# A graph layer kernel: its first unit of adj by banks, small loads later

**Profile.** One profiled execution on the slowest core, in us unless ns is written; L12 is line 12 of the kernel. 1 busy time (PEld: TensorE's weight loads), 2 busy tenths in 40 slices (PEclk: granted clock), 3 DMA queues, 4 the chain that ended last, 5 costly groups with the idle time before them and its releaser, 6 DMA issues.

```text
span 561.2 us, 6481 instructions
## 1 busy us (share of the span) xinstructions
PE 540.6 (96%) x2432; PEld 447.8 (80%) x2432; DVE 496.2 (88%) x455; ACT 434.7 (77%) x402; POOL 40.2 (7%) x24
## 2 busy tenths in 40 slices
PE   2999999999999999999999999999999999999992
PEld 2888888888888888888888888888888888888881
DVE  3889899899898899888888888998999999998795
ACT  4878777878887967777777777879888978878646
POOL 0000000000000000500000000222022021020022
PEclk9999999999999999999999999999999999999997
DMA  8999999999999999999999999989999999994013
GB/s 284 424 419 420 422 420 417 423 419 420 420 420 421 422 420 422 422 420 420 422 419 417 420 419 421 361 322 337 374 394 415 402 370 378 399 364 196 0 39 113
DMA packets 30847, 208.19 MB, mean 371 GB/s; under 512 B 3680, under 2 KB 3936, under 8 KB 5984
## 3 DMA queue, kind: packets, MB, share of 16 engines
q1 hardware_dynamic: 30240, 207.63, 91.3%
q10 hardware_dynamic: 576, 0.15, 0.1%
HBM read 205.67 MB, written 2.10 MB: 370 GB/s over the span
## 4 chain that ended last, share of the span: by engine, by line
PE 92%; DVE 2%; issue 1%; POOL 1%; DMA 1%; ACT 1%; POOLq 0%; ACTq 0%; SPq 0%; DVEq 0%
PE bank L344 20%; PE bank L338 20%; PE bank L335 20%; PE bank L298 10%; PE bank L301 10%; PE bank L305 10%; PE bank L353 1%; POOL rstd L405 1%; DMA raw<-in_adj_dram 1%; DVE stats L446 1%; DVE moments L449 0%; ACT high L184 0%; PE bank L316 0%; PE bank L317 0%; PE bank L320 0%
## 5 line engine op out<-in xcount | busy, mean ns | idle before, releaser
L421 DVE TENSOR_TENSOR low<-raw,high 128x2048 fp32r<-128x2048 f32 x192 | 436.6, 2289 | 48.4 <-PE bank L344 20.0
L187 ACT ACTIVATE high<-raw 128x2048 fp32r<-128x2048 f32 x128 | 243.2, 1915 | 61.3 <-PE bank L344 59.6
L184 ACT ACTIVATE high<-raw 128x2048 fp32r<-128x2048 f32 x64 | 122.9, 1921 | 36.4 <-DMA raw<-in_adj_dram 36.4
L344 PE MATMUL bank<-low,stat_high 128*128 128x512 f32 x512 | 138.4, 392 | 0.0
L335 PE MATMUL bank<-high,stat_low 128*128 128x512 f32 x512 | 137.2, 390 | 0.0
L338 PE MATMUL bank<-high,stat_high 128*128 128x512 f32 x512 | 136.9, 389 | 0.0
L338 PEld LDWEIGHTS bank<-high,stat_high 128*128 128x128 f32 x512 | 96.1, 188 | 20.1
L335 PEld LDWEIGHTS bank<-high,stat_low 128*128 128x128 f32 x512 | 95.9, 188 | 20.0
L344 PEld LDWEIGHTS bank<-low,stat_high 128*128 128x128 f32 x512 | 95.0, 188 | 18.9
L298 PE MATMUL bank<-high,stat_low 128*128 128x512 f32 x248 | 67.6, 395 | 10.1 <-ACT high L184 10.1
L301 PE MATMUL bank<-high,stat_high 128*128 128x512 f32 x248 | 67.1, 393 | 0.0
(11 more groups left out here) (39 smaller groups left out, 123.9 us busy)
## 6 DMA issues: line engine op xcount, KB each, us to landing
raw<-in_adj_t_dram SPq DMA_DIRECT2D x128, 1024.0 KB, 8.4
raw<-in_adj_dram SPq DMA_DIRECT2D x64, 1024.0 KB, 21.2
nodes<-in_x_dram SPq DMA_DIRECT2D x8, 256.0 KB, 21.1
nodes<-in_x_dram SPq DMA_DIRECT2D x2, 1024.0 KB, 9.5
out_dram<-nodes SPq DMA_DIRECT2D x8, 256.0 KB, 2.1
w_t_sb<-in_w_t_dram ACTq DMA_DIRECT2D x1, 64.0 KB, 9.2
bias_row<-in_b_dram ACTq DMA_DIRECT2D x1, 64.0 KB, 10.3
evals_sb<-in_evals_dram ACTq DMA_DIRECT2D x1, 16.0 KB, 3.7
```

Of the source, the lines that this page charges most:

```text
L184: act.activation(high[u % HIGHS][:, :], raw[u % RAWS][:, :], ACT.Copy, accum_out=row_parts[:, tile:tile + 1, h]).then_inc(high_ready, 1)
L187: act.activation(high[u % HIGHS][:, :], raw[u % RAWS][:, :], ACT.Copy).then_inc(high_ready, 1)
L344: mm = pe.matmul(psum[k][:, :], s_high[:, m, :], a_low[:, cols], start=False, stop=(g == GROUPS - 1 and m == GROUP - 1))
L421: dve.tensor_tensor(low[u % LOWS][:, :], raw[u % RAWS][:, :], high[u % HIGHS][:, :].bitcast(fp32), ALU.subtract).then_inc(low_ready, 1)
```

**Starting point.**

| what | value |
|---|---|
| time, median of 3 runs | 562.15 us (562.08 to 563.08) |
| time of the profiled execution | 563.05 us |
| its span | 561.2 us |
| TensorE matmul busy | 540.6 us (96%) |
| VectorE busy | 496.2 us (88%) |
| ScalarE busy | 434.7 us (77%) |
| GpSimd busy | 40.2 us (7%) |
| read from and written to memory | 370 GB/s over the span |

**Computes.**

```python
# x: 4096 x 128, adj: 4096 x 4096, float32
def L0(x, evals, evecs, t):
    x_spec = einsum('nk,nc->kc', evecs, x)
    coefs = exp(-evals * clip(t[0], 1e-08, None))[:, None]
    return einsum('nk,kc->nc', evecs, coefs * x_spec)

def L1(x, adj, W, b):
    d = power(adj.sum(axis=1), -0.5)        # inf becomes 0
    return (d[:, None] * adj * d[None, :]) @ x @ W.T + b

x = layernorm(x + L0(x, evals, adj, t))
x = layernorm(x + L1(x, adj, W, b))
```

**Change tried.** Unit 0 is loaded as four pieces of 128x512 with a semaphore each, split piece by piece, and multiplied in a function of its own, bank by bank. The first tile of x is loaded and split alone, from ScalarE's queue; the other three tiles of the group follow unit 1. The next groups of x are issued two units later than before. The four small inputs move to SyncE's queue, behind unit 9, and what is computed from evals and t moves to units 14 and 15. The row sum of the first half tile now comes in four parts, which VectorE adds in two small operations in the second pass.

```diff
@@ sync: the order of the loads
-            load_x(0)
-            for u in range(UNITS):
-                if u < PASS and u % BANKS == 2 and u // BANKS + 1 < GROUPS:
+            for q in range(HALF_BANKS):
+                cols = slice(q * BANK, (q + 1) * BANK)
+                sp.dma_start(raw[0][:, cols], adj[0:P, cols]).then_inc(first_raw_loaded[q], 16)
+            load(1)
+            sp.dma_start(nodes[:, 1:GROUP, :], x[:, C:GROUP * C].rearrange("p (m c) -> p m c", m=GROUP - 1))\
+                .then_inc(x_loaded[0], 16)
+            for u in range(2, UNITS):
+                if u < PASS and u % BANKS == 4 and u // BANKS + 1 < GROUPS:
                     load_x(u // BANKS + 1)
+                if u == RAWS:
+                    sp.dma_start(evals_sb[:, :], evals).then_inc(small_loaded, 16)
+                    sp.dma_start(t_sb[:, :], t.partition_broadcast(P)).then_inc(small_loaded, 16)
+                    sp.dma_start(w_t_sb[:, :], w_t).then_inc(weights_loaded, 16)
+                    sp.dma_start(bias_row[:, :], b.partition_broadcast(P)).then_inc(weights_loaded, 16)
...
@@ scalar
-            act.dma_start(evals_sb[:, :], evals).then_inc(small_loaded, 16)
-            act.dma_start(t_sb[:, :], t.partition_broadcast(P)).then_inc(small_loaded, 16)
-            act.dma_start(w_t_sb[:, :], w_t).then_inc(weights_loaded, 16)
-            act.dma_start(bias_row[:, :], b.partition_broadcast(P)).then_inc(weights_loaded, 16)
+            act.dma_start(nodes[:, 0, :], x[:, 0:C]).then_inc(first_x_loaded, 16)
+
+            def first_high(q):
+                cols = slice(q * BANK, (q + 1) * BANK)
+                act.wait_ge(first_raw_loaded[q], 16)
+                act.activation(high[0][:, cols], raw[0][:, cols], ACT.Copy, accum_out=first_parts[:, q:q + 1])\
+                    .then_inc(high_ready if q == HALF_BANKS - 1 else first_high_ready, 1)
...
-            stat_high_part(0)
-            for u in range(PASS):
+            act.wait_ge(first_x_loaded, 16)
+            act.activation(stat_high[0][:, 0, :], nodes[:, 0, :], ACT.Copy).then_inc(first_stat_high, 1)
+            for q in range(HALF_BANKS):
+                first_high(q)
+            split_high(1)
+            act.wait_ge(x_loaded[0], 16)
+            act.activation(stat_high[0][:, 1:GROUP, :], nodes[:, 1:GROUP, :], ACT.Copy).then_inc(stat_high_ready, 1)
+            for u in range(2, PASS):
                 split_high(u)
-                if u == 4:
+                if u == RAWS + 5:
...
@@ tensor
+            def first_products():
+                s_high, s_low = stat_high[0][:, 0, :], stat_low[0][:, 0, :]
+                for q in range(HALF_BANKS):
+                    cols = slice(q * BANK, (q + 1) * BANK)
+                    if q == HALF_BANKS - 1:
+                        pe.wait_ge(high_ready, 1)
+                    else:
+                        pe.wait_ge(first_high_ready, q + 1)
+                    pe.matmul(psum[q][:, :], s_high, high[0][:, cols], start=True, stop=False)
+                    if q == 0:
+                        pe.wait_ge(first_stat_ready, 1)
+                    pe.matmul(psum[q][:, :], s_low, high[0][:, cols], start=False, stop=False)
+                    if q == HALF_BANKS - 1:
+                        pe.wait_ge(low_ready, 1)
+                    else:
+                        pe.wait_ge(first_low_ready, q + 1)
+                    mm = pe.matmul(psum[q][:, :], s_high, low[0][:, cols], start=False, stop=False)
+                mm.then_inc(products_done, 1)
...
             pe.wait_ge(constants_ready, 3)
-            for u in range(PASS - HALVES):
+            first_products()
+            for u in range(1, PASS - HALVES):
                 row_products(u)
...
@@ vector
-            stat_low_part(0)
-            for u in range(PASS):
+            dve.wait_ge(first_stat_high, 1)
+            dve.tensor_tensor(stat_low[0][:, 0, :], nodes[:, 0, :], stat_high[0][:, 0, :].bitcast(fp32),
+                              ALU.subtract).then_inc(first_stat_ready, 1)
+            for q in range(HALF_BANKS):
+                first_low(q)
+            split_low(1)
+            dve.wait_ge(stat_high_ready, 1)
+            dve.tensor_tensor(stat_low[0][:, 1:GROUP, :], nodes[:, 1:GROUP, :],
+                              stat_high[0][:, 1:GROUP, :].bitcast(fp32), ALU.subtract).then_inc(stat_ready, 1)
+            for u in range(2, PASS):
                 split_low(u)
-                if u == 3:
+                if u == RAWS + 4:
...
```

More of the change, by code:

```diff
@@ L74, in spectral_gcn_kernel @@
         row_parts = sb("row_parts", [P, TILES, HALVES])
+        first_parts = sb("first_parts", [P, HALF_BANKS])
+        first_pairs = sb("first_pairs", [P, HALVES])
         row_sum = sb("row_sum", [P, TILES])
@@ L92, in spectral_gcn_kernel @@
         x_loaded = [sem(f"x_loaded{g}") for g in range(GROUPS)]
+        first_x_loaded = sem("first_x_loaded")
+        first_raw_loaded = [sem(f"first_raw_loaded{q}") for q in range(HALF_BANKS)]
+        first_stat_high = sem("first_stat_high")
+        first_stat_ready = sem("first_stat_ready")
+        first_high_ready = sem("first_high_ready")
+        first_low_ready = sem("first_low_ready")
         x_back = [sem(f"x_back{h}") for h in range(HALVES)]
@@ L122, in spectral_gcn_kernel, with load_count @@
         block = ctx.enter_context(nc.Block())
+        def load_count(u):
+            return 16 * (u // RAWS + (u % RAWS != 0))
         def tiles_of(g):
@@ L172, in _ @@
         def _(act):
-            act.dma_start(evals_sb[:, :], evals).then_inc(small_loaded, 16)
-            act.dma_start(t_sb[:, :], t.partition_broadcast(P)).then_inc(small_loaded, 16)
-            act.dma_start(w_t_sb[:, :], w_t).then_inc(weights_loaded, 16)
-            act.dma_start(bias_row[:, :], b.partition_broadcast(P)).then_inc(weights_loaded, 16)
+            act.dma_start(nodes[:, 0, :], x[:, 0:C]).then_inc(first_x_loaded, 16)
[4 more added lines that the diff above has]
+                    .then_inc(high_ready if q == HALF_BANKS - 1 else first_high_ready, 1)
             def split_high(u):
-                act.wait_ge(raw_loaded[u % RAWS], 16 * (u // RAWS + 1))
+                act.wait_ge(raw_loaded[u % RAWS], load_count(u))
                 if u >= HIGHS:
@@ L399, in _ @@
                 .then_inc(constants_ready, 1)
-            pool.wait_ge(row_step, 4)
+            pool.wait_ge(row_step, 6)
             pool.tensor_tensor(row_pow[:, :], row_safe[:, :], minus_half[:, :], ALU.pow).then_inc(row_pow_ready, 1)
@@ L415, in step_done, with first_low @@
                 dve.wait_ge(norm_step, steps[0])
+            def first_low(q):
+                cols = slice(q * BANK, (q + 1) * BANK)
+                if q == HALF_BANKS - 1:
+                    dve.wait_ge(high_ready, 1)
+                else:
+                    dve.wait_ge(first_high_ready, q + 1)
+                dve.tensor_tensor(low[0][:, cols], raw[0][:, cols], high[0][:, cols].bitcast(fp32), ALU.subtract)\
+                    .then_inc(low_ready if q == HALF_BANKS - 1 else first_low_ready, 1)
             def split_low(u):
@@ L512, in _ @@
                     dve.wait_ge(high_ready, PASS)
+                    dve.tensor_tensor(first_pairs[:, :], first_parts[:, 0:HALVES], first_parts[:, HALVES:HALF_BANKS],
+                                      ALU.add).then_inc(row_step, 1)
+                    dve.wait_ge(row_step, 1)
+                    dve.tensor_tensor(row_parts[:, 0, 0:1], first_pairs[:, 0:1], first_pairs[:, 1:2], ALU.add)\
+                        .then_inc(row_step, 1)
+                    dve.wait_ge(row_step, 2)
                     dve.tensor_tensor(row_sum[:, :], row_parts[:, :, 0], row_parts[:, :, 1], ALU.add)\
                         .then_inc(row_step, 1)
-                    dve.wait_ge(row_step, 1)
+                    dve.wait_ge(row_step, 3)
                     dve.tensor_scalar(row_zero[:, :], row_sum[:, :], 0.0, None, ALU.is_equal).then_inc(row_step, 1)
                     dve.tensor_scalar(row_keep[:, :], row_sum[:, :], 0.0, None, ALU.not_equal).then_inc(row_step, 1)
-                    dve.wait_ge(row_step, 3)
+                    dve.wait_ge(row_step, 5)
                     dve.tensor_tensor(row_safe[:, :], row_sum[:, :], row_zero[:, :], ALU.add).then_inc(row_step, 1)
```

**Predicted.** TensorE was taken to set the time, almost without a hole after its first wait. Of 5 us gained at the start, 1.2 us of slack plus 1.8 us of earlier transfers, 3.0 us, would reach the end: 559.1 us, range 558.0 to 560.7.

**Effect.** About level: a run takes 0.33% more time than it did.

The changed kernel takes 564.37 us (median of 7 runs, 563.83 to 565.33) where the kernel before takes 562.83 us in the same series: a ratio of 1.0033, 95% interval 1.0023 to 1.0043. It is slower by 1.5 us by the medians and by 1.9 us by the ratio; 3.0 us faster had been forecast. The profiled execution took 564.57 us, with a span of 562.8 us (before: 563.05 and 561.2).

What follows compares the result with a forecast made beforehand.

Steps and rivals of the forecast that it cites:

- The step that failed: Loads moved later from the start: said to come while transfers run ahead of TensorE, so costing nothing.
- The second term: Transfers for units 1 to 4 come forward: about 1.0 us from 0.4 MB less ahead, perhaps 0.8 from the dip.
- The 0.4 MB that no longer lie ahead of unit 2: Rest of x and the small loads, no longer ahead of unit 2: about 1.0 us at 420 GB/s.
- the dip at 5 to 7 us: Transfer rate of 205 to 246 GB/s early on, put down to the small loads; removing it gives perhaps 0.8 us.
- may take some of it back: Unit 0's short rows of 2 KB might reduce the gain from earlier transfers; no size given.
- The first step: Start of TensorE: 64 KB of x and 256 KB of adj suffice, first matmul at 5.0 us instead of 10.09.
- The named risk: TensorE idles between units 0 and 1, slow matmuls last through units 1 and 2: 0.8 us later, 562.9 us.

**Why the prediction was wrong.**

The forecast was 559.1 us, 3.0 us faster than before; the changed kernel took 564.37 us, 1.5 us slower by the medians (562.83 before) and 1.9 by the ratio of 1.0033. The main cause is the place of the four small loads: behind the tenth unit they stand in line with the loads of adj in the first pass. With these loads alone moved further, behind the fortieth unit, and all else of the change kept, the kernel took 561.5 us, 2.9 us less. With them alone moved behind the tenth unit in the kernel before, it took 563.35 us, 1.0 us more than before (562.36 in that series); moved behind the fortieth instead, 561.53 us. By the measured times, the other half of the loss comes only where the start by banks and early small loads meet. The place behind the tenth unit is not the only bad one there: with the small loads put back at the start of the changed kernel it took 565.14 us.

The step that failed is the sentence "the loads set back come at a time when transfers run ahead of TensorE, and cost nothing". The transfers run ahead by little. A unit takes 2.49 us to load and 2.72 us to multiply, and a group of x comes with every eighth unit; before, TensorE had 1.2 us of slack at unit 2, and at unit 12 the low part was ready about 2.1 us ahead (ScalarE began at 41.06 us, its 1.92 and VectorE's 2.29 us and their hand-over of some 0.1 us end at 45.4, and the products of the low part began at 47.45). The 0.15 MB of small loads would take 0.35 us at 420 GB/s; with them there, the four units behind unit 9 took 13.73 us, against 10.59 us with the small loads late, 3.1 us more. Unit 12 came 3.0 us later than before (44.09 against 41.06 us), 0.9 us more than that slack; 0.8 us of the 3.0 came from the slower start, at unit 9 already, so that in this profile nearly all of the wait needed both. So TensorE waited for the low part of unit 12 until 48.47 us, 1.02 us later than it worked on it before, and its last matmuls of the kernel were 1.16 us late.

Why the small loads cost so much behind the tenth unit stays open. It is not their bytes: with two of them moved on to the fortieth unit, the other two, 16.5 KB in 256 rows, still cost 2.2 us. It is not the number of their rows or loads alone either: in the same queue behind the fortieth unit all four held the loads of adj up by 0.6 us, and in the kernel before, on a queue of their own at the start, their packets took 1.6% of the 16 DMA engines' first 40 us, 0.6 us. Behind the tenth unit the engines stood partly idle (busy share 0.80 at 31 to 34 us, 1.03 with the small loads late). Part of the 3.1 us may not be theirs: with no small load in that stretch, it took 11.46 us in the kernel before and 12.17 us in the kernel before with the small loads late, for the same bytes as in the 10.59 us.

The Trainium skill's page "DMA: Bandwidth & Descriptors", section "Bandwidth", gives 0.68 us of transfer for 4 KB and 0.95 us for 64 KB, measured on another way of issuing; by it the four loads would take some 3.3 us, an estimate from that page (two of 64 KB, two near the smaller one). The trace agrees in one place only: 3.1 us behind the tenth unit, but 0.6 us behind the fortieth; and the 2.2 us of the two smaller ones alone are more than that table leads to, about 1.4 us.

The second term, units landing 1.8 us earlier, did not come: unit 1 landed at 11.80 us against 10.71, unit 2 at 14.79 against 14.67. Its reason was half right. The 0.4 MB that no longer lie ahead of unit 2 are right in size, though they are the second group of x and the small loads, not the rest of the first group. With the small loads alone out of the start, the dip at 5 to 7 us vanished and the first matmul came 0.8 us earlier, as forecast. But the four pieces of unit 0 have rows of 2 KB instead of 8, and transfers fell to 143 to 264 GB/s at 4 to 7 us with them, where one load of rows of 8 KB passed at 410 to 429. The prediction named the short rows as something that "may take some of it back"; in this profile they took all of it. With unit 0 in one load (small loads late) the first matmul came at 7.43 instead of 5.11 us and the time fell from 561.5 to 560.72 us (the intervals overlap); whether by the longer rows or by the fewer loads was not separated. And without any start by banks, the kernel with late small loads is as fast (561.53 us) as with it (561.5 us).

The first step was right: the first matmul at 4.93 us (forecast 5.0), the wait cut from 10.1 to 4.9 us. It is worth nothing by itself, since unit 0 is done before unit 1 is there. TensorE idled 2.4 us, the granted clock fell to 0.50 by 15.5 us, when it was at work again, and unit 1 took 4.2 us; unit 3 began at 21.13 us, where it had begun at 21.16. The named risk, slow matmuls in units 1 and 2, did come for unit 1 and a part of unit 2. The Trainium skill's page "TensorE: Matmul & The Clock Gate", Part 1, says that an idle array is put at half its clock and gets the full one back by working; the trace agrees (0.50 from 15.5 to 18.5 us, after the idling, and 1.00 again from 19 us under steady work). The half clock is not the main cause: with the small loads late, the kernel took 561.5 us with the half clock in place, and with four extra matmuls that kept the full clock 561.27 us, not to be told from it. With the small loads behind the tenth unit, extra matmuls that kept the full clock gave 563.56 us, 0.8 us less than without; but unit 1 landed 1.8 us earlier in that profile, so that a share of up to 0.8 us for the clock is neither shown nor excluded.

About 0.4 us of the loss lies in the last normalisations, in one late start of a VectorE operation (0.54 us behind GpSimd's result, 0.17 in the kernel before). It stands in the profiles of all eleven kernels with the start by banks (0.52 to 0.54) and in none of the three without it. What causes it wasn't tried.

Still open, too, is why small loads at the start and the start by banks together are the slowest of all (565.14 us): the profiled execution was the fastest of that kernel and does not show it.

**What to carry to other kernels.**

Before a load is moved off a start, look for where the slack has really grown: find the unit at which the consumer comes closest to its data, and price small loads from a trace of the very place where they are to go, not by their bytes: the same four loads cost 3.1 us behind the tenth unit and 0.6 us behind the fortieth. An earlier first matmul is worth no more than the landing of the next units allows, so a first piece that is cut small and slows what follows gains nothing. Here one load of full rows for unit 0, split and multiplied by banks, with the small loads behind the fortieth unit, took 560.72 us, 1.8 us less than before.

**What had not been expected of the hardware.**

Small loads of 0.15 MB went with a delay of the large ones by 3.1 us in the same queue behind the tenth unit, by 1.9 us there from a queue of their own, and by 0.6 us in the same queue behind the fortieth. One unit of adj can also land 0.9 to 1.5 us late in that early stretch with no small load near it (kernel before, and the same with the small loads late). Loads in rows of 2 KB, which later take 0.65 us for 256 KB (unit 4 behind unit 3 at 3.15 instead of 2.49 us), pass with a dip when they come in the first 10 us, be they pieces of adj (143 GB/s) or of x (231 GB/s at 9 us with the small loads alone moved). And the landing of unit 1 differed from 9.39 to 11.80 us between profiles of kernels whose loads are the same up to it, more than the whole effect under study.
